# Decoder attention with the last source tile packed into 96 rows, and its activation on GpSimd

## The edit

In the last tile of each head only 32 rows are loaded. ScalarE writes their high part to rows 0 to 31 and 64 to 95, VectorE their rest to rows 32 to 63, and TensorE takes one pass over 96 rows in place of three over 128. The other side is stacked alike: the normed encoder output of the last tile has its 32 rows repeated three times ahead of the projection, and `EH` holds the rest in rows 64 to 95 (`EL`'s last tile is gone). The last pair's pieces are loaded and split in 148 columns in place of 256. The elu of the attention (`first_end`) goes from VectorE, two operations, to GpSimd, three.

```diff
 # after the encoder: ScalarE, then VectorE
                         if t % 4 in (0, 1) and t // 4 + 2 <= NCH:
+                            wait(act, em_dve, min(t, 6))
                             normed(t // 4 + 2, t % 4)
...
                         dve.wait_ge(em_act, t + 1)
+                        if t == 4:
+                            last = (T - 1) * P
+                            dve.tensor_copy(HM[:, :, last + Q:last + PACK].rearrange("p k (r n) -> p k r n", r=2),
+                                            HM[:, :, last:last + Q].unsqueeze(2).broadcast_to([P, KT, 2, Q])).then_inc(part_out, 1)
+                        if t == T - 1:
+                            dve.tensor_tensor(EH[2 * Q:PACK, t, :], bank[t % 8][2 * Q:PACK, :], EH[2 * Q:PACK, t, :].bitcast(FP32),
+                                              ALU.subtract).then_inc(em_dve, 1)
+                            continue
...
 # loads
+                            c = rows_of(n)
+                            if short(k):
+                                b = T - 1
+                                sp.dma_start(w[k % WS][0:Q, b - a, 0:c].bitcast(FP32), weights[n][0:Q, T - 1, 0:c]).then_inc(w_in[k % WS], 16)
                             if k >= AHEAD:
-                                sp.dma_start(w[k % WS][:, 0:b - a, :].bitcast(FP32), weights[n][:, a:b, :]).then_inc(w_in[k % WS], 16)
+                                sp.dma_start(w[k % WS][:, 0:b - a, 0:c].bitcast(FP32), weights[n][:, a:b, 0:c]).then_inc(w_in[k % WS], 16)
...
 # TensorE
                         for m in range(a, b):
+                            if m == T - 1:
+                                t = pe.matmul(into, EH[0:PACK, m, h * D3:(h + 1) * D3], whi[k % HS][0:PACK, m - a, 0:rows_of(n)],
+                                              start=False, stop=True)
+                                continue
...
 # ScalarE
-                        act.activation(whi[k % HS][:, 0:b - a, :], w[k % WS][:, 0:b - a, :].bitcast(FP32), ACT.Copy)\
+                        c = rows_of(k // NPC)
+                        if short(k):
+                            b = T - 1
+                            for r in (0, 2):
+                                act.activation(whi[k % HS][r * Q:(r + 1) * Q, b - a, 0:c], w[k % WS][0:Q, b - a, 0:c].bitcast(FP32), ACT.Copy)
+                        act.activation(whi[k % HS][:, 0:b - a, 0:c], w[k % WS][:, 0:b - a, 0:c].bitcast(FP32), ACT.Copy)\
                            .then_inc(whi_ready, 1)
...
 # VectorE
-                        dve.tensor_tensor(w[k % WS][:, 0:b - a, :], w[k % WS][:, 0:b - a, :].bitcast(FP32),
-                                          whi[k % HS][:, 0:b - a, :].bitcast(FP32), ALU.subtract).then_inc(wlo_ready, 1)
+                        c = rows_of(k // NPC)
+                        if short(k):
+                            b = T - 1
+                            dve.tensor_tensor(whi[k % HS][Q:2 * Q, b - a, 0:c], w[k % WS][0:Q, b - a, 0:c].bitcast(FP32),
+                                              whi[k % HS][0:Q, b - a, 0:c].bitcast(FP32), ALU.subtract).then_inc(part_out, 1)
+                        dve.tensor_tensor(w[k % WS][:, 0:b - a, 0:c], w[k % WS][:, 0:b - a, 0:c].bitcast(FP32),
+                                          whi[k % HS][:, 0:b - a, 0:c].bitcast(FP32), ALU.subtract).then_inc(wlo_ready, 1)
...
 # GpSimd, ahead of its part in the final norms
+                    def first_end(n):
+                        p, h = divmod(n, H3)
+                        pool.wait_ge(e1_ready, n + 1)
+                        pool.tensor_scalar(u1[n % 2][:, :], e1[n % 2][:, :], 1.0, -1.0, ALU.min, ALU.add).then_inc(u1_ready, 1)
+                        if h == 0 and p >= 2:
+                            pool.wait_ge(z_done, M1 + KT * (p - 1))
+                            pool.wait_ge(s_ready, M1 + KT * (p - 1))
+                        pool.tensor_scalar(Y[p % 2][:, h, :], at[n % 2][:, :], 0.0, None, ALU.max).then_inc(u1_ready, 1)
+                        pool.wait_ge(u1_ready, 2 * n + 2)
+                        pool.tensor_tensor(Y[p % 2][:, h, :], Y[p % 2][:, h, :], u1[n % 2][:, :], ALU.add).then_inc(y_ready, 1)
+
+                    for n in range(HEADS):
+                        first_end(n)
```

More of the change, by code:

```diff
@@ L1913, in build, with short, landed @@
             PIECES_ALL = NPC * HEADS
+            def short(k):
+                return k % NPC == NPC - 1
+            def landed(k):
+                return W_BASE[k % WS] + 16 * sum(1 + short(x) for x in range(k % WS, k + 1, WS))
             XB, NB = 2 * WS, 7
             xin = [w[t // 2][:, t % 2 * 2:t % 2 * 2 + 2, :].bitcast(FP32).rearrange("p a n -> p (a n)") for t in range(XB)]
-            X_BASE = [W_BASE[k] + 16 * len(range(k, PIECES_ALL, WS)) for k in range(WS)]
+            X_BASE = [landed(PIECES_ALL - WS + (k - PIECES_ALL) % WS) for k in range(WS)]
             xo = [common[:, k * D:(k + 1) * D] for k in range(KT)]
@@ L1979, in attend @@
                             pe.matmul(into, EH[:, m, h * D3:(h + 1) * D3], lo, start=False, stop=False)
-                            t = pe.matmul(into, EL[:, m, h * D3:(h + 1) * D3], hi, start=False, stop=(m == T - 1))
+                            t = pe.matmul(into, EL[:, m, h * D3:(h + 1) * D3], hi, start=False, stop=False)
                         t.then_inc(piece_done, 1)
@@ L2030, in split @@
                         a, b = PIECES[k % NPC]
-                        act.wait_ge(w_in[k % WS], W_BASE[k % WS] + 16 * (k // WS + 1))
+                        act.wait_ge(w_in[k % WS], landed(k))
                         if k >= HS:
                             act.wait_ge(piece_done, k - HS + 1)
-                        act.activation(whi[k % HS][:, 0:b - a, :], w[k % WS][:, 0:b - a, :].bitcast(FP32), ACT.Copy)\
+                        c = rows_of(k // NPC)
[4 more added lines that the diff above has]
+                        act.activation(whi[k % HS][:, 0:b - a, 0:c], w[k % WS][:, 0:b - a, 0:c].bitcast(FP32), ACT.Copy)\
                            .then_inc(whi_ready, 1)
@@ L2039, in first @@
                         if n >= 2:
-                            act.wait_ge(u1_ready, n - 1)
+                            act.wait_ge(u1_ready, 2 * (n - 1))
                         act.activation(e1[n % 2][:, :], at[n % 2][:, :], ACT.Exp).then_inc(e1_ready, 1)
@@ L2099, in first @@
                            .then_inc(at_ready, 1)
[L2101 to L2112, removed]
                     def second(p, f):
@@ L2116, in second @@
                         dve.wait_ge(e_ready, M1 + n + 1)
+                        dve.wait_ge(y_ready, H3 * p + f + 1)
                         if n >= 2:
@@ L2139, in _ @@
                                 rest(k)
-                            if k == NPC * n + HS - 1 and n > 0:
-                                first_end(n - 1)
                             if k == NPC * n + HS and n >= H3 + 1:
@@ L2144, in _ @@
                     first(HEADS - 1)
-                    first_end(HEADS - 1)
                     second(PAIRS - 2, KT - 1)
```

## What the kernel has to compute

```python
emb = _mlp_block(Xn, enc_mlp_W, enc_mlp_b, enc_mlp_bn_gamma, enc_mlp_bn_beta)
Yh = emb.reshape(n, H, D).transpose(1, 0, 2)
Y = jnp.einsum('hij,hjd->hid', att, Yh)
Y = jnp.einsum('hnd,hed->hne', Y, W)
Yc = Y.transpose(1, 0, 2).reshape(n, F)
Yc = jax.nn.elu(Yc)
out = _mlp_block(Yc, dec_mlp_W, dec_mlp_b, dec_mlp_bn_gamma, dec_mlp_bn_beta)
# _mlp_block: h = elu(x @ Wm.T + bm) + x, then the batch norm over the nodes
```

## The kernel as it stood

| | |
|---|---|
| median of 3 runs | 3156.31 us (3154.5 to 3160.24) |
| the profiled execution | 3159.61 us, its span 3157.8 us |
| busy over the span | PE 94%, VectorE 83%, ScalarE 64%, GpSimd 8% |
| decoder's attention | about 2693 to 3111 us |
| DMA queue 10, whole program | 5520 packets, 7.87 MB, 0.7% of 16 engines' span |

### Its profile

How to read it: one execution, slowest core, us unless ns; L and a number is a source line. 1 busy time by engine, 2 the same in 40 slices (tenths; PEclk the granted TensorE clock), 3 DMA queues, 4 the chain that set the end, 5 groups by cost and what they waited for, 6 DMA issues and landing times. The chain is left out here.

```text
span 3157.8 us, 39998 instructions
## 1 busy us (share of the span) xinstructions
PE 2974.6 (94%) x15295; PEld 2191.8 (69%) x15295; DVE 2615.5 (83%) x3466; ACT 2006.4 (64%) x1907; POOL 252.6 (8%) x425
## 2 busy tenths in 40 slices
PE   6899999999988999996999996999999979999998
PEld 6533333333336788885788885888888867999996
DVE  6899999999968677776777756888888878899998
ACT  1599989999963222223444437888888855666665
POOL 0000000000006111110000011001001000000001
PEclk9999999999999999998999998999999989999999
DMA  7310110000004678778333326667767770889887
GB/s 270 111 69 27 69 43 17 17 9 17 9 27 152 248 290 302 286 277 304 110 114 114 114 84 260 262 242 271 268 241 271 269 267 21 302 319 314 314 312 259
DMA packets 164908, 573.98 MB, mean 182 GB/s; under 512 B 17963, under 2 KB 31491, under 8 KB 155376
## 3 DMA queue, kind: packets, MB, share of 16 engines
q1 hardware_dynamic: 138176, 463.35, 40.4%
q0 software_dynamic: 21024, 100.21, 8.6%
q10 hardware_dynamic: 5520, 7.87, 0.7%
HBM read 368.19 MB, written 203.17 MB: 181 GB/s over the span
## 5 line engine op out<-in xcount | busy, mean ns | idle before, releaser
L586 PE MATMUL bank<-dist,HA 128*65 128x512 f32 x1500 | 577.4, 542 | 0.0
L1661 PE MATMUL bank<-pt,HA 128*128 128x256 f32 (+1 forms) x1936 | 488.5, 372 | 0.0
L586 PEld LDWEIGHTS bank<-dist,HA 128*65 128x65 f32 x1500 | 205.9, 138 | 358.4 <-issue 332.6
L1561 DVE COPY pt<-bank 128x512 f32<-128x512 f32 (+1 forms) x440 | 264.0, 630 | 103.8 <-PE bank L1645 102.1
L1661 PEld LDWEIGHTS bank<-pt,HA 128*128 128x128 f32 x1936 | 321.5, 191 | 20.7
L550 ACT ACTIVATE dist<-dist 128x1408 f32<-128x1408 f32 (+1 forms) x250 | 323.6, 1322 | 3.1
L1645 PE MATMUL bank<-idt,XT 128*128 128x128 f32 x1694 | 263.8, 276 | 31.4 <-ACT pt L1508 16.0
L1645 PEld LDWEIGHTS bank<-idt,XT 128*128 128x128 f32 x1694 | 211.5, 142 | 86.3 <-ACT pt L1508 23.4
L586 PE MATMUL bank<-common,HA 128*65 128x512 f32 (+2 forms) x612 | 243.4, 547 | 8.2 <-ACT common L550 8.2
L541 ACT ACTIVATE dist<-dist,neg_t 128x1408 f32<-128x1408 f32 (+1 forms) x148 | 209.9, 1418 | 38.8 <-DVE dist L492 37.0
L1553 DVE CUSTOM_DVE_ANT_0 XT<-XT,shared 128x2708 f32<-128x2708 f32 x77 | 228.6, 2970 | 4.3 <-ACT XT L1496 3.4
(11 more groups left out here) (271 smaller groups left out, 6816.8 us busy)
## 6 DMA issues: line engine op xcount, KB each, us to landing
weights<-pt SPq DMA_DIRECT2D x220, 512.0 KB, 3.8
shared<-weights SPq DMA_DIRECT2D x88, 512.0 KB, 6.9
w<-weights SPq DMA_DIRECT2D x88, 512.0 KB, 6.7
at<-in_adj_tiles SPq DMA_DIRECT2D x22, 1408.0 KB, 7.7
rows<-in_adj_rows SPq DMA_DIRECT2D x22, 1408.0 KB, 7.1
HB<-in_adj_rows SPq DMA_DIRECT2D x44, 677.0 KB, 6.3
rows_low<-HB POOLq DMA_DIRECT2D x44, 677.0 KB, 3.3
shared<-rows_low POOLq DMA_DIRECT2D x22, 1354.0 KB, 7.8
```

The costliest lines, as they stand in the source:

```text
L586: mm = pe.matmul(sums_bank(hh, k)[0:FW, 0:hi - a * P], HA[0:P, m, (hp * 2 + hh) * FW:(hp * 2 + hh + 1) * FW], d[:, a * P:hi], start=(m == ...
L1561: dve.tensor_copy(dst, src).then_inc(kept_dve, 1)
L1661: t = pe.matmul(acc_t[n % 2][:, 0:rows_of(n)], HA[:, m, h * D3:(h + 1) * D3], pt[n % 2][:, m, :, :].rearrange("p r n -> p (r n)")[:, 0:row ...
```

## A guess before measuring

The prediction took TensorE to bound the decoder's attention. From 3156.3 us it took 10.5 for dropped passes and added 2.3 for GpSimd's end, 0.4 for the stacking copy and 0.5 for the clock: 3149 us, range 3142 to 3158.

## Measured

Run time went up by 0.56%.

The changed kernel takes 3174.18 us (3173.53 to 3174.76, 4 runs) against 3155.4 us (3154.12 to 3160.24) for the kernel before: ratio 1.0056, 95% interval 1.0041 to 1.0071. The forecast was 3149 us. The profiled execution took 3174.76 us, its span 3172.9 us.

A forecast was written before the change was run, and what follows sets the result against it.

The forecast's parts named there:

- TensorE as the bound, and the saving of two passes: Attention heads: TensorE, busy all 140 us, sets the time; 88 passes fewer of 0.12 us save 10.5 us.
- Off the path: Attention loop: VectorE, ScalarE and DMA keep up with TensorE; VectorE needs about 8.2 of a head's 9.3 us.
- the central forecast: Whole kernel: 3149 us, range 3142 to 3158; faster by over 0.2% given 0.56.
- rival: Attention loop: GpSimd makes VectorE's work a fifth longer, 9.9 us a head, 18 us above before, 3174 us; slower given 0.10.
- DMA moves 3% less in 3% less time, so its rate stays: Attention loads: the DMA engines, at 314 GB/s and share 0.90, keep their rate and add no time.
- The end after the last head: After the last head: TensorE waits for GpSimd's three operations, 3 to 3.5 us against VectorE's 0.75, giving back about 2.3 us.
- a lower clock after the longer pause: After the last head: the longer pause lowers the clock, adding 0.5 us.
- The 0.4 us for the stacking copy: Ahead of the heads: the stacking copy of the encoder's output adds some 0.4 us.
- Small packets in the last four heads: Last four heads: 592-byte packets take 10.9 us a head against TensorE's 9, some 5 us; within 0.2% given 0.34.

## Looking back

### Why the prediction was wrong

**The main cause.** The changed kernel is 0.56% slower because VectorE's list, the operations that it takes in order, became longer than TensorE's: a full head took 9.57 us and takes 9.90 us, where TensorE's own passes need 9.33 us. Each head lost 0.71 us of elu work from that list, which looked like room. But in the packed kernel the elu stands where VectorE waits for ScalarE: ScalarE takes the exponential of the scaled sum first and then three copies of the short piece (two of 32 rows, 0.83 us, and the main one, 0.63 us). With the elu on VectorE 0.35 us a head is idle there, without it 1.0 us. And VectorE is slowed beside GpSimd's operations: the activation's sum takes 0.96 us in place of 0.42, the new 32-row subtraction 0.58 us where it takes 0.41 alone. So 0.71 us went out of the list, and 0.65 us of idleness and 0.70 us of slowing came in. With the elu put back on VectorE the kernel took 3160.04 us, level with before; with only the exponential moved behind the copies, which cut both costs, 3164.31 us; with GpSimd's operations cut to one column 3160.32 us; with half of the bytes of the four-tile pieces left out it stayed at 3173.76 us and 9.89 us a full head. The elu on GpSimd without the packing left the full heads at 9.57 us. So neither the packing nor the move of the elu makes the loop slower by itself, and the loads don't set its pace: it is VectorE's list with both.

**TensorE as the bound, and the saving of two passes.** Right as TensorE's own time. The forecast was 10.5 us for 88 passes of 0.12 us, 0.24 us a head. With its other limits taken away the packing does save that: with the elu on VectorE and half of the bytes of the four-tile pieces left out a full head took 9.33 us (9.28 to 9.39 us in all of them) against 9.57 us, and the kernel 3148.89 us (ratio 0.9971); with GpSimd on one column, the exponential moved and the same half loads 3147.73 us. The kernel before was not run with half loads; TensorE had no pause in its stretch, and all but one of its full heads took 9.52 to 9.65 us.

**"Off the path": VectorE.** This step failed. The prediction summed VectorE's operations, found about 8.2 of 9.3 us, and took the difference for room. The sum itself holds: with GpSimd on one column VectorE was busy for 241.76 of 280 us at 9.58 us a head, 8.3 us. But it leaves out when an operation's input is there, and the central forecast put the slowing at nothing. In the kernel before VectorE was busy 128.66 of 140 us without holding TensorE up; in the changed one 123.94 of 140 us, less, and it does hold it up: 8.8 us of work a head and 1.0 us idle at a fixed place in its list.

The prediction also named a rival: GpSimd slowing VectorE by a fifth, so that a head takes 9.9 us and the kernel 3174 us. Both numbers came out, the second to 0.2 us, but in part by luck. The slowing lengthened VectorE's work from 8.3 to 8.8 us, a fifteenth, and the rest of the 9.90 us is idleness, which the rival did not have. Moved alone, without the packing, GpSimd's elu cost no loop time (9.57 us a full head) and 3.1 us in all.

**The slowing beside GpSimd.** The sum (`s`), which reads two operands on chip in SBUF, went from 419 to 963 ns beside GpSimd's addition. The Trainium skill ("SBUF — State Buffer", Who interferes with whom) says that a VectorE instruction with two SBUF inputs contends with a GpSimd instruction that reads SBUF. The trace agrees in the loop: with GpSimd on one column `s` took 418 ns. It doesn't agree after the last head, where `s` took 0.43 us beside GpSimd's maximum with a constant, which reads SBUF too. In the loop it goes both ways: GpSimd's own addition took 1.06 us beside the sum and 0.73 us at the end, where VectorE has nothing of the kind beside it. The price was not in the sum at all.

**"DMA moves 3% less in 3% less time, so its rate stays": the loads.** The second failed step, which alone would have taken the gain. It took a rate that was just enough as one that would stay enough. With the packing and VectorE's elu the loads ran at 306 GB/s and share 0.89, where they had run at 314 and 0.90, and full heads took from 9.32 to 10.76 us, 9.61 us in the mean; with fewer bytes TensorE closed its pauses (137.83 to 140 of 140 us) and they took 9.33 us. In the kernel before, loads and TensorE were nearly level, with one long head (10.53 us) and no pause on TensorE in the stretch shown; the sign was a DMA share of 0.90, and ScalarE waiting for loads for 63 us of 280. Whether it is the rate itself or the round of eight buffers, where a load of a four-tile piece takes about 7 us to land with full pieces and 4.1 us with half ones, stays open: half loads change both, and no run had more buffers. The further small load of 32 rows is not enough for it by itself, as it is in the kernels with half loads too.

**The end after the last head.** Right in kind: 2.3 us were forecast for GpSimd's three operations and 0.5 us for a lower clock after the longer pause. TensorE's pause for GpSimd's result is 1.99 us in the changed kernel, where it had waited 0.4 us for VectorE's elu. Where the granted clock stayed at 1.00 behind that pause, the end grew by 1.9 us (46.1 to 48.0 us: GpSimd's elu without the packing, and the changed kernel with the exponential moved). In the changed kernel the clock was 0.73 from 3126 to 3130 us, and the end grew by 3.1 us. GpSimd's operations took 1.08, 0.85 and 0.73 us there, 2.7 us in all and less than the 3 to 3.5 us expected. The 0.4 us for the stacking copy can't be told: the copy took 0.29 us, and the start of the heads behind it scatters by some 8 us from trace to trace.

**Small packets in the last four heads.** The forecast lesser loss of 5 us did not come. In the kernel with GpSimd on one column and the exponential moved, the last four steps of the scaled sum took 34.8 us with full loads and 34.8 us with half loads, and TensorE's last products started 8.87, 8.87, 8.87 and 7.53 us apart in both.

### What to carry to other kernels

Taking work off an engine that waits for others in a fixed order is worth only what its list gets shorter, so lay its waits beside its operations: work that stands in front of a wait can be nearly free, and moving it away turns it into idleness (here 0.71 us of work into 0.65 us). Before moving an elementwise operation to GpSimd, look which two-input operations of VectorE will run beside it, and for those with both inputs in SBUF count up to 2.3 times their time (419 to 963 ns here). And where the bound engine has no pause but the DMA engines are at 0.9, treat the loads as a second bound at the same height: test it with lighter loads before counting a saving on the first.

### What was not expected of the hardware

- The slowing is not the same for every pair. Beside GpSimd's addition `s` took 0.96 us; at the end, beside GpSimd's maximum with a constant, the same operation took its 0.43 us (3125.93 us, while that one ran from 3125.66 to 3126.51 us). The 32-row subtraction took 0.58 in place of 0.41 us beside that same maximum in the loop. With the exponential moved the slowing went from `s` to the rests of four tiles (1217 to 1305 ns).
- A GpSimd operation on one input of 256 columns (`u`) took 1.08 us at the end and 1.26 us in the loop, more than its addition of two inputs (0.73 us at the end); a line through the durations of wider operations of two inputs had given 1.2 us for each.
